# Three norms on VectorE, and routing weights carried in the slot rows

### Which function is being tuned?

```python
m = mean(x); v = var(x); xn = (x - m) / sqrt(v + eps)      # third norm, 4096 tokens of 256
shared = (silu(xn @ sg.T) * (xn @ su.T)) @ sd.T * sigmoid(xn @ sgw.T)     # 704 wide
rw, sel = top_k(softmax(xn @ gate_w.T), 2);  rw = rw / rw.sum()
for each token n:  out[n] = sum over its 2 experts e of rw[n, e] * (silu(g) * h) @ w_down[e]   # g, h = xn[n] @ w_gate_up[e]
x = x + out + shared
```

### What does the change do?

`CP = 3` and `NV = 3` are new. The norm of the last three chunks leaves GpSimd for VectorE (rstd stays on GpSimd). A slot row gets two more columns: a head (destination, weight) in front of the values and a tail (destination, weight) behind them. The first copy of a token is written with the head, the second with the tail, 258 floats of 260, through a view of `slots_x` in pairs of floats; what isn't written stays zero, so head plus tail is the destination or the weight. ScalarE multiplies by the weight as it takes the expert output out of PSUM. The two rows per token are then added without weights, a chunk of four tiles at a time; for the last three chunks GpSimd first adds the two rows to each other.

```diff
-XW = D + 2
-NZ = 12
+XW = D + 4
+NZ = 13
 CB = 6
+CP = 3
+NV = 3
@@ GpSimd
                 rstd(e, 2)
+                if e >= CH - NV:
+                    return
                 pool.wait_ge(ln[2][3], e + 1)
...
+            pairs_x = slots_x.rearrange("r (q a) -> (r q) a", a=2)
             for t in range(T):
                 for j in range(2):
-                    pool.indirect_dma_start(slots_x, bass.IndirectOffsetOnAxis(ap=SLOT[:, j, t:t + 1], axis=0),
-                                            XN3T[:, t, :], None).then_inc(sc, 16)
+                    pool.indirect_dma_start(pairs_x, bass.IndirectOffsetOnAxis(ap=SLOT[:, j, t:t + 1], axis=0),
+                                            XN3T[:, t, 2 * j:2 * j + D + 2], None).then_inc(sc, 16)
...
+            for c in range(CH - CP, CH):
+                pool.wait_ge(yg_in[c], 16)
+                pool.tensor_tensor(YG[c][:, :, 0, :], YG[c][:, :, 0, :], YG[c][:, :, 1, :], ALU.add).then_inc(y_sum, 1)
@@ ScalarE
-                act.copy(YE[:, k % 4, :], pO[k % 2][:, 0:D]).then_inc(e_yev, 1)
+                act.wait_ge(e_wgt, s + 1)
+                act.activation(YE[:, k % 4, :], pO[k % 2][:, 0:D], ACT.Copy, scale=WGT[:, k % 8:k % 8 + 1]).then_inc(e_yev, 1)
@@ VectorE
+            def third_norm(e):
+
+                dve.wait_ge(t3_ps, 2 * e)
+                dve.wait_ge(xn3_save, 16 * e)
+                normalize(e, 2, lambda j: XN3C[:, j, :])
...
             second_residual(last - 2)
-            first_residual(last)
+            first_sum(last)
+            third_norm(last - 2)
+            first_stats(last)
...
             second_residual(last - 1)
+            third_norm(last - 1)
             softmax_dif(last)
...
             second_residual(last)
+            third_norm(last)
             hid(0, 3)
@@ VectorE, per expert tile
-                dve.scalar_tensor_tensor(DESTF[:, k:k + 1], XE[:, k % 4, D + 1:D + 2], ECODE[:, bass.ds(s, 1)], XE[:, k % 4, D:D + 1],
-                                         ALU.is_equal, ALU.add).then_inc(e_row, 1)
-                dve.wait_ge(e_row, s + 1)
-                dve.tensor_scalar(DEST[:, k:k + 1], DESTF[:, k:k + 1], YROW[:, T + k % 4:T + k % 4 + 1], None, ALU.max).then_inc(e_dest, 1)
+                head, tail = XE[:, k % 4, 0:2], XE[:, k % 4, D + 2:XW]
+                dve.tensor_tensor(WGT[:, k:k + 1], head[:, 1:2], tail[:, 1:2], ALU.add).then_inc(e_wgt, 1)
+                dve.scalar_tensor_tensor(DEST[:, k:k + 1], head[:, 0:1], tail[:, 0:1], YROW[:, T + k % 4:T + k % 4 + 1],
+                                         ALU.add, ALU.max).then_inc(e_dest, 1)
@@ VectorE, the tail
-            def combine(t):
-                dve.wait_ge(yg_in[t // TPC], 16)
-                for j in range(2):
-                    if j:
-                        dve.wait_ge(comb1, t + 1)
-                    dve.scalar_tensor_tensor(X[:, t, :], YG[t // TPC][:, t % TPC, 1 - j, :], RW[:, j, t:t + 1], X[:, t, :],
-                                             ALU.mult, ALU.add).then_inc(comb if j else comb1, 1)
+            def combine(c, w):
+                dve.wait_ge(yg_in[c], 16)
+                xc = X[:, TPC * c:TPC * c + TPC, :]
+                if c >= CH - CP:
+                    dve.wait_ge(y_sum, c - (CH - CP) + 1)
+                if w:
+                    dve.wait_ge(comb1, c + 1)
+                dve.tensor_tensor(xc, xc, YG[c][:, :, w, :], ALU.add).then_inc(comb1 if w == 0 and c < CH - CP else comb, 1)
+
+            sums = [(c, w) for c in range(CH) for w in range(2 if c < CH - CP else 1)]
+            share = (0, 0, 1, 1, 1, 1, 2, 1, 2, 1, 2, 1)
```

More of the change, by code:

```diff
@@ L96, in decoder_layer @@
         LOG = sb("LOG", [P, T, E + 1])
-        RW = sb("RW", [P, 2, T])
         SIG = sb("SIG", [P, T])
@@ L100, in decoder_layer @@
         EID = sb("EID", [P, ST], I32)
-        ECODE = sb("ECODE", [P, ST])
         YROW = sb("YROW", [P, T + 4])
-        DESTF = sb("DESTF", [P, 8])
+        WGT = sb("WGT", [P, 8])
         DEST = sb("DEST", [P, 8], I32)
@@ L230, in decoder_layer @@
         XE = XN3[:, 0:4 * XW].rearrange("p (b d) -> p b d", b=4)
+        assert 4 * XW == 1040
         XET = XN3[:, 1040:1552].rearrange("p (b d) -> p b d", b=2)
@@ L310, in decoder_layer @@
         xe_in = [sem(f"xe_in{k}") for k in range(4)]
-        e_t, e_tev, e_w, e_gu, e_silu, e_h, e_dn, e_yev, e_row, e_dest = (
-            sem(n) for n in ("e_t", "e_tev", "e_w", "e_gu", "e_silu", "e_h", "e_dn", "e_yev", "e_row", "e_dest"))
+        e_t, e_tev, e_w, e_gu, e_silu, e_h, e_dn, e_yev, e_wgt, e_dest = (
+            sem(n) for n in ("e_t", "e_tev", "e_w", "e_gu", "e_silu", "e_h", "e_dn", "e_yev", "e_wgt", "e_dest"))
         ye_out = [sem(f"ye_out{k}") for k in range(4)]
         yg_in = [sem(f"yg_in{c}") for c in range(CH)]
-        comb1, comb = sem("comb1"), sem("comb")
+        y_sum, comb1, comb = sem("y_sum"), sem("comb1"), sem("comb")
         stored = sem("stored")
@@ L384, in _ @@
                 sp.wait_ge(ln[2][4], TPC * (d + 1))
-                sp.dma_start(XN3T[:, bass.ds(TPC * d, TPC), 0:D], XN3C).then_inc(xn3_save, 16)
+                sp.dma_start(XN3T[:, bass.ds(TPC * d, TPC), 2:2 + D], XN3C).then_inc(xn3_save, 16)
                 sp.wait_ge(t3_a, 2 * d + 2)
@@ L402, in load @@
                 wait(sp, e_t, s - 3)
+                wait(sp, e_wgt, s - 3)
                 wait(sp, e_dest, s - 3)
@@ L416, in _ @@
             for c in range(CH):
-                sp.wait_ge(comb, TPC * (c + 1))
+                sp.wait_ge(comb, c + 1)
                 sp.wait_ge(s_res, TPC * (c + 1))
@@ L1242, in tx @@
                 for h in range(KD):
-                    last = pe.transpose(pT[k % 2][:, h * P:h * P + P], XE[:, k % 4, h * P:h * P + P], IDENT[:, :])
+                    last = pe.transpose(pT[k % 2][:, h * P:h * P + P], XE[:, k % 4, 2 + h * P:2 + h * P + P], IDENT[:, :])
                 last.then_inc(e_t, 1)
@@ L1428, in softmax_prob, with first_sum, first_stats @@
                                   ALU.mult).then_inc(prob, 1)
-            def first_residual(d):
+            def first_sum(d):
                 dve.wait_ge(bo_in, d + 1)
                 residual(d, pT, wo_ps, x1)
+            def first_stats(d):
                 dve.wait_ge(x1, 2 * d + 2)
@@ L1435, in first_residual @@
                 stats(d, 1)
+            def first_residual(d):
+                first_sum(d)
+                first_stats(d)
+            def third_norm(e):
+                dve.wait_ge(t3_ps, 2 * e)
+                dve.wait_ge(xn3_save, 16 * e)
+                normalize(e, 2, lambda j: XN3C[:, j, :])
             def second_residual(f):
@@ L1597, in weights @@
                 step(dve.reciprocal(RSUM, SUM))
-                step(dve.tensor_tensor(RW[:, 0, :], M1, RSUM, ALU.mult))
-                step(dve.tensor_tensor(RW[:, 1, :], M2, RSUM, ALU.mult))
+                step(dve.tensor_tensor(XN3T[:, :, 1], M1, RSUM, ALU.mult))
+                step(dve.tensor_tensor(XN3T[:, :, D + 3], M2, RSUM, ALU.mult))
                 step(dve.memset(CUM[0][:, 0:16, :], 0.0))
@@ L1602, in weights @@
                 step(dve.memset(TMP[3][:, 64:128], 0.0))
-                step(dve.tensor_copy(XN3T[:, :, D], YROW[:, 0:T]))
-                step(dve.tensor_copy(XN3T[:, :, D + 1], PK1))
+                step(dve.tensor_copy(XN3T[:, :, 0], YROW[:, 0:T]))
+                step(dve.tensor_scalar(XN3T[:, :, D + 2], YROW[:, 0:T], 1.0, None, ALU.add))
             tot = CUM[1]
@@ L1637, in slots @@
                     step(dve.tensor_reduce(SMALL[:, 7 + j, :], te(0), AX_X, ALU.add))
-                step(dve.tensor_copy(SLOT[:, 0, :], SMALL[:, 7, :]))
-                dve.tensor_copy(SLOT[:, 1, :], SMALL[:, 8, :]).then_inc(slots_rdy, 1)
+                step(dve.tensor_scalar(SLOT[:, 0, :], SMALL[:, 7, :], float(XW // 2), None, ALU.mult))
+                dve.tensor_scalar(SLOT[:, 1, :], SMALL[:, 8, :], float(XW // 2), 1.0, ALU.mult, ALU.add).then_inc(slots_rdy, 1)
             def tile_experts():
@@ L1645, in tile_experts @@
                 step(dve.tensor_reduce(TMP[0][:, 0:ST], GE, AX_X, ALU.add))
-                step(dve.tensor_scalar(ECODE[:, :], TMP[0][:, 0:ST], float(E - 1), -1.0, ALU.min, ALU.mult))
-                step(dve.tensor_scalar(ECODE[:, :], ECODE[:, :], float(E), None, ALU.add))
                 dve.tensor_scalar(EID[:, :], TMP[0][:, 0:ST], float(E - 1), float(EW), ALU.min, ALU.mult).then_inc(eid_rdy, 1)
@@ L1728, in _ @@
             hidden(ST - 1, ST - 1)
-            def combine(t):
-                dve.wait_ge(yg_in[t // TPC], 16)
-                for j in range(2):
-                    if j:
-                        dve.wait_ge(comb1, t + 1)
-                    dve.scalar_tensor_tensor(X[:, t, :], YG[t // TPC][:, t % TPC, 1 - j, :], RW[:, j, t:t + 1], X[:, t, :],
-                                             ALU.mult, ALU.add).then_inc(comb if j else comb1, 1)
+            def combine(c, w):
[8 more added lines that the diff above has]
```

(11 more changed lines are left out.)

### What did one profiled run look like?

One profiled execution on the slowest core, in us unless ns is written; L12 is line 12 of the kernel. 1 busy time (PEld: TensorE's weight loads), 2 busy tenths in 40 slices (PEclk: granted clock), 3 DMA queues, 4 the chain that ended last, 5 costly groups with the idle time before them and its releaser, 6 DMA issues.

```text
span 709.7 us, 16413 instructions
## 1 busy us (share of the span) xinstructions
PE 663.8 (94%) x5918; PEld 524.7 (74%) x5919; DVE 418.0 (59%) x1079; ACT 296.8 (42%) x628; POOL 244.7 (34%) x261
## 2 busy tenths in 40 slices
PE   3999999999999999997799999999999999999994
PEld 2888888855567676685576556888888888888883
DVE  4655546256676786663334883544565556654897
ACT  2444444465555556432214221332445555555321
POOL 4222224001032344313320037777236656655000
PEclk9999999999999999998899999999999999999997
DMA  8931111000301111011101019622235555553942
GB/s 293 343 135 53 50 50 74 26 3 1 124 1 61 60 60 38 25 59 60 50 11 60 0 38 329 230 103 102 64 101 162 163 157 157 163 158 109 418 191 94
DMA packets 43856, 77.61 MB, mean 109 GB/s; under 512 B 7649, under 2 KB 32033, under 8 KB 42785
## 3 DMA queue, kind: packets, MB, share of 16 engines
q1 hardware_dynamic: 35920, 57.69, 23.8%
q0 software_dynamic: 6912, 18.95, 7.5%
q10 hardware_dynamic: 976, 0.33, 0.2%
HBM read 34.86 MB, written 33.70 MB: 97 GB/s over the span
## 4 chain that ended last, share of the span: by engine, by line
PE 85%; DVE 7%; POOL 3%; issue 2%; DMA 1%; ACT 1%; ACTq 0%; DVEq 0%; POOLq 0%
PE pO L770 26%; PE pK L770 23%; PE pF L770 18%; PE pT L770 11%; PE pT L1243 3%; PE pT L977 3%; POOL ARENA L492 2%; DVE X L1736 2%; PE pT L790 1%; DMA BQK<-in_bq 1%; DVE ln_st L1294 1%; PE pT L1024 1%; DVE X L1409 0%; DVE SPLIT L1543 0%; ACT XN L546 0%
## 5 line engine op out<-in xcount | busy, mean ns | idle before, releaser
L529 POOL DMA_INDIRECT rows_y<-XN,DEST x80 | 80.4, 1004 | 71.4 <-DVE DEST L1712 64.6
L441 POOL TENSOR_SCALAR ln_ve<-ln_mv 128x4 f32<-128x4 f32 x24 | 5.7, 237 | 236.0 <-DVE ln_mv L1298 234.6
L770 PE MATMUL pK<-XN 128*128 128x128 f32 x640 | 85.2, 276 | 1.5 <-DVE XN L1698 1.5
L523 POOL DMA_INDIRECT slots_x<-XN,SLOT x64 | 64.5, 1007 | 63.5 <-DVE SLOT L1639 44.3
L770 PE MATMUL pO<-SPLIT 128*128 128x256 f32 (+2 forms) x456 | 75.0, 312 | 5.3 <-DVE SPLIT L1543 3.9
L770 PEld LDWEIGHTS pK<-XN 128*128 128x128 f32 x640 | 77.8, 192 | 2.1 <-DVE XN L1698 1.7
L770 PE MATMUL pT<-SPLIT 128*128 128x256 f32 (+1 forms) x480 | 76.0, 311 | 0.0
L770 PEld LDWEIGHTS pO<-SPLIT 128*128 128x128 f32 (+1 forms) x456 | 64.9, 192 | 12.7 <-DVE SPLIT L1543 4.5
L770 PEld LDWEIGHTS pT<-SPLIT 128*128 128x128 f32 x480 | 66.3, 193 | 10.7 <-issue 5.3
L674 ACT ACTIVATE WQO<-pK 128x512 f32<-128x512 f32 (+1 forms) x48 | 28.4, 595 | 62.7 <-PE pK L770 62.6
L770 PE MATMUL pO<-ARENA,XN 128*128 x160 | 47.9, 381 | 0.3 <-DVE XN L1703 0.3
(11 more groups left out here) (222 smaller groups left out, 1369.4 us busy)
## 6 DMA issues: line engine op xcount, KB each, us to landing
slots_x<-ARENA SPq DMA_DIRECT2D x12, 860.0 KB, 6.1
XN<-slots_x SPq DMA_DIRECT2D x80, 129.0 KB, 2.0
X<-in_x SPq DMA_DIRECT2D x8, 512.0 KB, 5.7
XN<-ARENA SPq DMA_DIRECT2D x8, 512.0 KB, 3.3
XT<-ARENA SPq DMA_DIRECT2D x8, 512.0 KB, 3.1
ARENA<-in_wgu SPq DMA_DIRECT2D x2, 2048.0 KB, 17.2
XN<-rows_y SPq DMA_DIRECT2D x4, 1024.0 KB, 8.7
ARENA<-rows_y SPq DMA_DIRECT2D x4, 1024.0 KB, 17.1
```

The source lines that it names most:

```text
L523: pool.indirect_dma_start(slots_x, bass.IndirectOffsetOnAxis(ap=SLOT[:, j, t:t + 1], axis=0), XN3T[:, t, :], None).then_inc(sc, 16)
L529: pool.indirect_dma_start(rows_y, bass.IndirectOffsetOnAxis(ap=DEST[:, s % 8:s % 8 + 1], axis=0), YE[:, s % 4, :], None).then_inc(ye_out[s ...
L770: return pe.matmul(out_, lhsT, rhs, start=start, stop=stop, **kw)
```

### How long did it take before?

| what | us |
|---|---|
| median of 3 runs | 710.27 (709.57 to 711.14) |
| the profiled execution, its time | 711.5 |
| the profiled execution, its span | 709.7 |
| busy: TensorE, VectorE, ScalarE, GpSimd | 663.8, 418.0, 296.8, 244.7 |
| TensorE idle before the transposes of L977, waiting for GpSimd, 310 to 376 us | 10.3 |
| scatter into `slots_x` (L523): first issue, last issue | 417.7, 500.4 |
| last matmuls of shared chunk 5 | from 512.4 to 516.9 |
| TensorE begins shared chunk 6; second slice of chunk 7 | 650.8; 677.4 |
| one shared chunk at full pace (start of second slice to the same of the next) | 24.1 |
| last expert addition ends on VectorE | 704.9 |

### What happened to the run time?

New time over old: 0.9782, so faster.

The changed kernel took 694.93 us (median of 4 runs, 693.92 to 695.64), the kernel before 710.34 us beside it; the ratio is 0.9782, 95% interval 0.9765 to 0.9799. That is 15.4 us less. The profiled executions differ by more, 709.7 against 692.1 us of span, because the one before was a long run of its kernel (711.5 us) and the one after a short one (693.9 us).

| landmark | before, us | after, us | moved by |
|---|---|---|---|
| transposes of the second norm in front of the first late third norm (start) | 312.61 | 312.08 | -0.53 |
| last two down products of shared chunk 3 (start) | 468.36 | 454.85 | -13.51 |
| the same of chunk 6 | 674.34 | 660.96 | -13.38 |
| end of the span | 709.7 | 692.1 | -17.6 |

What follows compares the result with a forecast made beforehand. The prediction took TensorE to be saturated in between and waiting for another engine at the two ends of the change; 7.9 us from the norms and 5.7 from the tail made 13.6 us less, 696.7 us, range 693 to 703.

Steps and rivals of the forecast that it cites:

- The wait in front of the transposes shrinks by 3.7, 3.3 and 0.9 us: Third norms of chunks 5, 6 and 7 on VectorE instead of GpSimd: TensorE waits less before its transposes, sum 7.9 us.
- That is all that the norms are worth: Third norms of the last three chunks: the shorter TensorE waits were their whole gain, 7.9 us.
- The saturated stretch behind passes the gain on: Between the norms and the tail TensorE is saturated, so the 7.9 us gained before it carries through.
- The tail gains 5.7 us: End of the kernel, chunk 7: VectorE's final four additions start near 699 us instead of at 704.9, about 5.7 us.
- VectorE's additions shrink to 15.9 us: Tail: 64 weighted additions, 29.8 us together, become thirteen whole-chunk additions of 1.22 us, 15.9 us.
- chunk 7 then ends at TensorE's pace: Tail: second slice begun at 677.4 us, 24.1 us per chunk less the next one's first slice; last product near 699 us.
- GpSimd's three sums should hide: Tail: GpSimd's sums are due after TensorE has worked on chunk 7 for a while, so they should add no time.
- The weighting out of PSUM costs nothing: Expert output: the weighting replaces a same-size copy on ScalarE, which idles in a loop set by TensorE; no time.
- The way to end slower: Scatter through pairs: each of 64 issues 0.7 us longer, 45 us less slack and gain, about 729 us; slower 0.05.

### Why was the prediction right, and where its terms were off?

The forecast was 13.6 us less, 696.7 us; 15.4 us less were measured, 694.93 us, inside the range of 693 to 703. The main cause of the outcome is the move of the last three third norms from GpSimd to VectorE: the kernel before with only this changed took 698.16 us beside 711.12, 13.0 us less; the rest of the change without it gave 5.1 us. The forecast named the right places, but about 5 us of what the norms gave came by a mechanism that it did not have; that the total came within 1.8 us is in part luck, as one term was too small and another too large.

- *The wait in front of the transposes shrinks by 3.7, 3.3 and 0.9 us.* Right. Measured from the last work in front of each gap, TensorE's transposes of chunk 5 came 3.8 us earlier, those of chunk 6 3.2 and those of chunk 7 about 0.9: 7.9 us, as forecast. (By the forecast's own rows, 5.14 us less 1.6, the first would have been 3.5.) VectorE made a tile in 407 ns, and was free when rstd was done.
- *That is all that the norms are worth.* This step failed; the term was 7.9 us and measured 13.0. The forecast priced the idle time and took the work behind it at full speed. Before, TensorE stood idle for 5.2 us in front of chunk 5 and 4.3 in front of chunk 6 and then ran at a granted clock of 0.50, so that transposes, products and router behind the gap took 5.38 us in chunk 5 and 4.96 in chunk 6; after, with the clock at 1.00, 2.82 each: 4.7 us more. That these belong to the clock and not to the norms was shown by leaving the norms on GpSimd and letting TensorE multiply, for nothing, during the two gaps: the same stretches took 2.82 us each at a clock of 1.00, the work behind them came 4.7 us earlier, and the kernel took 708.07 us beside 710.39, although GpSimd's norms took as long as before. The rows to see it were there: the transposes behind the gap took 1.97 us, and the same kind of eight transposes elsewhere 0.87.
- *The saturated stretch behind passes the gain on.* Right: 13.5 us at the end of shared chunk 3, 13.4 at the end of chunk 6, the expert tiles between them included (0.5 of both was there before the change acts).
- *The tail gains 5.7 us, because VectorE's additions shrink to 15.9 us and chunk 7 then ends at TensorE's pace.* Right in direction, too high, and the pace was not reached: the tail gained 4.2 us, the additions took 18.0, and TensorE's last product ended 23.3 us after it began the second slice of chunk 7, where the forecast had 21.6 (677.4 to 699). From 664.05 to 685.54 us the chain of waits still runs through VectorE. The step that failed is that GpSimd's three sums should hide: the forecast looked only at when their results were due, and not at what they do to VectorE while they run. An addition of 1.22 us took 3.39 us while GpSimd summed the rows of chunk 7 beside it. With no sums on GpSimd, and three more additions on VectorE, every addition took 1.2 us, the last product ended 22.0 us after the second slice began, and the tail was 5.5 us shorter than before (29.9 against 35.4 us), nearly the 5.7 of the forecast; the kernel took 693.40 us beside 710.39.
- *The weighting out of PSUM costs nothing.* Right for the kernel: it takes 475 ns on ScalarE where the copy took 373, and the stretch of the expert tiles kept its length (162.0 and 162.1 us from chunk 5 to chunk 6).
- *The way to end slower, a dearer scatter into the slot rows, did not come about:* an issue took 1007 ns, as before.

Of the 13.0 us of the norms, 0.4 are in neither part. The two errors, 5.1 us too little for the norms and 1.5 too much for the tail, partly cancel; with the 0.5 us that the trace after was ahead before the change acts, they make up the 17.6 us between the two profiled executions, of which the medians show 15.4.

### What carries over to other kernels?

A gap in TensorE can cost twice, once as idle time and once as slow work behind it: price it from a row that shows the work behind the gap beside the same work elsewhere, and look at the granted clock there. If the gap can't be closed, useless products that end before it does can give the second part back: here 4.7 us in place, 2.3 in the median. Where they outlasted the gap, by 4.3 us at the first one, the kernel took 716.08 us beside 711.12. Work that is handed to GpSimd to relieve VectorE should not read SBUF while VectorE has a chain of operations with two SBUF inputs on the path to the end.

### What did the runs show of the hardware?

- Where the expert tiles begin, TensorE waits about 1.5 us in all eight traces. In six of them the clock stayed at 1.00 there. In the two kernels with useless products in the gaps (5 and 4 of them, or 11 and 9), the granted clock was 0.50 right behind the wait, and the first eight gate and up matmuls took 2.08 us where they took 1.16 before. So one and the same short gap sometimes costs the clock and sometimes not, and what decides it, these runs don't show. With 5 and 4 products it took back 1.4 of the 4.7 us that they gained in place.
- GpSimd and VectorE held each other up for whole operations rather than sharing: 3.39 us for 1.22 when GpSimd was first; 3.05 for 2.40 on GpSimd when VectorE was first, and 2.89 for 0.68 on VectorE's next. The kernel with everything but the norms shows the second pair again (2.75 us on GpSimd, 2.89 on VectorE's next). Beside an operation of VectorE with one input in PSUM (four of 478 ns, of which the first two ran beside a sum of GpSimd), nothing got longer.
- Taking a copy of 128x256 floats out of PSUM with a scale per partition took ScalarE 475 ns, 102 more than the plain copy.
